# Graph attention turns: side jobs spread over slots, two xT buffers, a shifted second turn, and two logit passes moved a turn ahead

**Trace summary.** One profiled execution on the slowest core, in us unless ns is written; L12 is line 12 of the kernel. 1 busy time (PEld: TensorE's weight loads), 2 busy tenths in 40 slices (PEclk: granted clock), 3 DMA queues, 4 the chain that ended last, 5 costly groups with the idle time before them and its releaser, 6 DMA issues. The chain is left out here.

```text
span 972.1 us, 15898 instructions
## 1 busy us (share of the span) xinstructions
PE 900.9 (93%) x5080; PEld 682.8 (70%) x5080; DVE 690.1 (71%) x1725; ACT 703.2 (72%) x1488; POOL 413.8 (43%) x276
## 2 busy tenths in 40 slices
PE   5798999999999999999999999999999999999965
PEld 3667777676877767677776777767677776768734
DVE  4467676776777678776767877677687767778744
ACT  4677777767778786787877777777777877777632
POOL 1454444453434534453552444445344454445110
PEclk9999999999999999999999999999999999999987
DMA  2333020302222021222202222020222203100000
GB/s 81 88 82 103 5 58 12 86 27 70 55 66 57 1 80 43 66 58 64 59 2 71 53 65 58 24 76 24 69 55 66 58 1 89 35 11 13 11 12 11
DMA packets 63346, 47.75 MB, mean 49 GB/s; under 512 B 2720, under 2 KB 53024, under 8 KB 63264
## 3 DMA queue, kind: packets, MB, share of 16 engines
q1 hardware_dynamic: 62832, 46.15, 17.8%
q10 hardware_dynamic: 432, 0.59, 0.2%
HBM read 41.55 MB, written 5.18 MB: 48 GB/s over the span
## 5 line engine op out<-in xcount | busy, mean ns | idle before, releaser
L848 POOL TENSOR_TENSOR w_lo<-w,w_hi 128x1024 fp32r<-128x1024 f32 x126 | 297.3, 2381 | 388.4 <-DVE w_hi L646 388.4
L375 PE MATMUL score<-adj_r,w_hi 128*128 128x512 f32 x1024 | 313.7, 428 | 4.2 <-DVE w_lo L655 3.0
L614 DVE TENSOR_SCALAR zero_pen<-score 128x512 bf16<-128x512 f32 x256 | 175.6, 686 | 143.3 <-PE score L375 140.9
L375 PE MATMUL score<-adj_r,w_lo 128*128 128x512 f32 x1024 | 277.1, 392 | 0.0
L523 ACT ACTIVATE prob<-neg_h,neg_max 128x512 f32<-128x512 f32 x256 | 184.0, 719 | 120.1 <-DVE neg_max L624 118.1
L534 ACT COPY probT<-flip 128x512 f32<-128x512 f32 x320 | 185.1, 579 | 79.5 <-PE flip L394 78.2
L375 PEld LDWEIGHTS score<-adj_r,w_lo 128*128 128x128 f32 x1024 | 192.8, 188 | 44.1
L375 PEld LDWEIGHTS score<-adj_r,w_hi 128*128 128x128 f32 x1024 | 178.8, 190 | 56.5 <-issue 27.3
L394 PEld LDWEIGHTS flip<-ident,prob 128*128 128x128 f32 x1280 | 159.2, 140 | 70.0 <-issue 30.1
L551 ACT ACTIVATE w<-f_all,f,row_scale 128x512 f32<-128x512 f32 x252 | 200.3, 815 | 2.9 <-DMA f_all<-f_rows_dram 2.9
L624 DVE CUSTOM_DVE_ANT_0 neg_h<-score,zero_pen 128x512 f32<-128x512 f32 x256 | 177.0, 691 | 33.7 <-DVE zero_pen L614 0.6
(11 more groups left out here) (77 smaller groups left out, 736.9 us busy)
## 6 DMA issues: line engine op xcount, KB each, us to landing
adj_sb<-in_adj SPq DMA_DIRECT2D x15, 1024.0 KB, 5.9
f_all<-f_rows_dram SPq DMA_DIRECT2D x60, 256.0 KB, 9.7
xT_sb<-in_xT SPq DMA_DIRECT2D x16, 256.0 KB, 3.1
x_sb<-in_x SPq DMA_DIRECT2D x16, 256.0 KB, 4.5
out<-out_sb SPq DMA_DIRECT2D x16, 256.0 KB, 2.5
f_rows_dram<-f_rows SPq DMA_DIRECT2D x15, 64.0 KB, 1.5
adj_sb<-in_adj ACTq DMA_DIRECT2D x2, 256.0 KB, 6.5
adj_sb<-in_adj SPq DMA_DIRECT2D x2, 256.0 KB, 7.1
```

The costliest lines, as they stand in the source:

```text
L375: mm = nc.tensor.matmul(score[s % RING][:], part[:, b, i * P:(i + 1) * P], adj_r[t.p][:, b, :], start=(part is w_hi[k] and b == 0), stop=( ...
L614: nc.vector.tensor_scalar(zero_pen[s % 2][:], score[s % RING][:], 0.0, -BIG, ALU.is_equal, ALU.mult).then_inc(s_pen, 1)
L848: nc.gpsimd.tensor_tensor(w_lo[h % 2][:, part, :], w[h % 2][:, part, :], w_hi[h % 2][:, part, :].bitcast(F32), ALU.subtract).then_inc(s_lo, 1)
```

**Starting point.**

| | value |
|---|---|
| measured time, median of 3 | 974.89 us (974.78 to 975.32) |
| profiled execution: time, span | 973.87 us, 972.1 us |
| PE (TensorE matmul) busy | 900.9 us, 93% |
| DVE (VectorE) busy | 690.1 us, 71% |
| ACT (ScalarE) busy | 703.2 us, 72% |
| POOL (GpSimd) busy | 413.8 us, 43% |
| granted TensorE clock, mean | 0.989 |

**Reference program.**

```python
support = (x @ weight) -> [H, N, D];  f1 = support . u;  f2 = support . v
w      = leaky_relu(f1[None, :] + f2[:, None])           # per head, 512 x 512
masked = w @ where(row of adj is all zero, 1e-6, adj)
attn   = softmax(where(masked != 0, masked, -inf));  attn = where(masked != 0, attn, 0)
x1     = layernorm(x + tanh(attn @ support + bias + x @ proj_w.T + proj_b))
q, k, v = relu(x1 @ W.T + b)
h      = clip((q @ k.T) * adj, 0, 9e13) - 9e15 * (1 - adj)
out    = layernorm(x1 + softmax(h) @ v)
```

**Patch.** The side jobs of the next graph move to slots 8, 10 and 12 and those of the graph before one slot later; in turn 0 and turn 1 they have lists of their own. xT has two buffers, and its load is issued up to two graphs ahead, behind the wait for sp1; the loads of the first two graphs wait for nothing. In turn 1 the flips of the last three tiles of turn 0, the product with the values, and what follows it stand three or more slots later. Of head 1's four logit passes, blocks 0 and 1 run in slots 18 and 19 of the turn ahead. On VectorE, the block that makes row_scale and f1 stands behind the mask of its slot instead of before it.

```diff
--- before.py
+++ after.py
@@ -40,11 +40,14 @@
 UNITS = {4: 0, 8: 1, 12: 2, 16: 3}
 VALUES = 3
 HEADS = 5
-
-
-LOGITS = {3: ((1, 0), (1, 1), (1, 2), (1, 3)), 4: ((2, 0),), 5: ((2, 1),), 6: ((2, 2),), 7: ((2, 3),),
+SECOND = 1
+SECOND_LATER = 3
+
+
+LOGITS = {3: ((1, 2), (1, 3)), 4: ((2, 0),), 5: ((2, 1),), 6: ((2, 2),), 7: ((2, 3),),
           8: ((3, 0),), 9: ((3, 1),), 10: ((3, 2),), 11: ((3, 3),),
           14: ((H, 0),), 15: ((H, 1),), 16: ((H, 2),), 17: ((H, 3),)}
+NEXT_LOGITS = {18: (1, 0), 19: (1, 1)}
 ROUND = {4: 1, 18: H}
 ROUND_AHEAD = {8: 2, 12: 3}
 ROUND_FREE = {1: -1, 2: 7, 3: 11, H: 15}
@@ -69,12 +72,15 @@
 
 
 
-NEXT_JOBS = {3: "f2", 9: "sp0", 10: "sp1", 11: "f1"}
+NEXT_JOBS = {3: "f2", 8: "sp0", 10: "sp1", 12: "f1"}
 DENSE_JOBS = {4: "o0", 5: "o1", 6: "o2", 7: "o3"}
-PREV_JOBS = {13: "x1t", 15: "q", 16: "k", 17: "v"}
+PREV_JOBS = {14: "x1t", 16: "q", 17: "k", 18: "v"}
+SECOND_PREV_JOBS = {15: "x1t", 17: "q", 18: "k", 19: "v"}
+SECOND_FLIPS = {4: (-3, -2), 5: (-1,)}
+SECOND_COPIES = {4: (-2, -1)}
 FIRST_JOBS = {0: "f2", 1: "f1"}
 SCALAR_JOBS = ("f2", "x1t", "q", "k", "sp0", "sp1", "first_sp0", "first_sp1")
-SECOND_JOBS = {4: "first_sp0", 5: "first_sp1", 7: "f2", 9: "sp0", 10: "sp1", 11: "f1"}
+SECOND_JOBS = {4: "first_sp0", 6: "first_sp1", 7: "f2", 9: "sp0", 11: "sp1", 12: "f1"}
 
 
 class Turn:
@@ -86,6 +92,7 @@
         self.heads = 0 <= g < GRAPHS
         self.prev = 1 <= g <= GRAPHS
         self.dense = 2 <= g <= GRAPHS + 1
+        self.later = SECOND_LATER if g == SECOND else 0
         self.next = g < GRAPHS - 1
         jobs = {}
         if self.next:
@@ -93,7 +100,7 @@
         if self.dense:
             jobs.update(DENSE_JOBS)
         if self.prev:
-            jobs.update(PREV_JOBS)
+            jobs.update(SECOND_PREV_JOBS if g == SECOND else PREV_JOBS)
         self.job = dict(sorted(jobs.items()))
         self.side_base = before.side_base + len(before.job) if before else 0
         self.side = {name: self.side_base + i for i, name in enumerate(self.job.values())}
@@ -112,6 +119,8 @@
     def due_now(self, s, lag):
 
 
+        if self.g == SECOND and s < NB + lag:
+            return (SECOND_FLIPS if lag == LAG_T else SECOND_COPIES).get(s, ())
         return [s - lag] if self.has_tile(s - lag) else []
 
     def tile(self, s):
@@ -174,7 +183,7 @@
 
 
         x_sb = sb("x_sb", [P, NB, F])
-        xT_sb = sb("xT_sb", [P, N])
+        xT_sb = [sb(f"xT_sb{i}", [P, N]) for i in range(2)]
         adj_sb = [sb(f"adj_sb{i}", [P, NB, N]) for i in range(2)]
         adj_r = [sb(f"adj_r{i}", [P, NB, N], F32R) for i in range(2)]
         cap = [sb(f"cap{i}", [P, NB, N], BF16) for i in range(2)]
@@ -239,7 +248,7 @@
         s_uv = sem("w0_u_v_loaded")
         s_weights = sem("weights_loaded")
         s_x = sem("x_loaded")
-        s_xT = sem("xT_loaded")
+        s_xT = [sem(f"xT_loaded{i}") for i in range(2)]
         s_adj = [sem(f"adj_loaded{i}") for i in range(2)]
         s_f2_stored = sem("f2_stored")
         s_f2_all = [sem(f"f2_all_loaded{i}") for i in range(2)]
@@ -307,6 +316,10 @@
             def load(dst, src):
                 sp.dma_start(dst, src).then_inc(s_weights, 16)
 
+            def load_xT(graph):
+                sp.dma_start(xT_sb[graph % 2][:], xT[bass.ds(graph, 1)].rearrange("o f n -> (o f) n"))\
+                    .then_inc(s_xT[graph % 2], 16)
+
             sp.dma_start(wp[:, 0:P], w0).then_inc(s_uv, 16)
             sp.dma_start(uv_row[:, 1, :], v0.broadcast_to([P, P])).then_inc(s_uv, 16)
 
@@ -314,10 +327,8 @@
                 g, q = t.g, 1 - t.p
                 if t.next:
 
-                    if t.heads:
-                        sp.wait_ge(s_side, (t.side["first_sp1"] if g == 0 else t.before.side["sp1"]) + 1)
-                        sp.nop(nofuse=True)
-                    sp.dma_start(xT_sb[:], xT[bass.ds(g + 1, 1)].rearrange("o f n -> (o f) n")).then_inc(s_xT, 16)
+                    if g < 1:
+                        load_xT(g + 1)
 
                     if g < 0:
                         for b in (0, 2):
@@ -349,6 +360,11 @@
                         sp.dma_start(f2_all[q][:, h, :].rearrange("p (b c) -> p b c", b=NB),
                                      f_dram[q:q + 1, :, h, :].broadcast_to([P, NB, P])).then_inc(s_f2_all[q], 16)
 
+                if g + 2 < GRAPHS:
+                    sp.wait_ge(s_side, (t.side["first_sp1"] if g == 0 else t.before.side["sp1"]) + 1)
+                    sp.nop(nofuse=True)
+                    load_xT(g + 2)
+
                 if t.heads:
                     if t.prev:
                         sp.wait_ge(s_y, g)
@@ -416,8 +432,9 @@
                 mm.then_inc(s_heads, 1)
 
             def side_job(t, name):
+                xT_now = xT_sb[t.p if name[:5] == "first" else 1 - t.p]
                 if name in ("f2", "sp0", "sp1"):
-                    pe.wait_ge(s_xT, (t.g + 2) * 16)
+                    pe.wait_ge(s_xT[1 - t.p], ((t.g + 1) // 2 + 1) * 16)
                 if name == "first_sp0":
                     pe.wait_ge(s_weights, weights_loaded)
                 if name == "x1t":
@@ -429,12 +446,12 @@
                     pe.wait_ge(s_side_read, t.side[name])
                 if name == "f2":
                     for b in range(NB):
-                        mm = nc.tensor.matmul(side[b * D:(b + 1) * D, 0:P], w_f[:], xT_sb[:, b * P:(b + 1) * P],
+                        mm = nc.tensor.matmul(side[b * D:(b + 1) * D, 0:P], w_f[:], xT_now[:, b * P:(b + 1) * P],
                                               start=True, stop=True, tile_position=(0, b * D))
                 elif name in ("sp0", "sp1", "first_sp0", "first_sp1"):
                     for b in range(2):
                         at = (2 * int(name[-1]) + b) * P
-                        mm = nc.tensor.matmul(side[:, b * 2 * P:(b + 1) * 2 * P], xT_sb[:, at:at + P], wp[:],
+                        mm = nc.tensor.matmul(side[:, b * 2 * P:(b + 1) * 2 * P], xT_now[:, at:at + P], wp[:],
                                               start=True, stop=True)
                 elif name == "f1":
                     mm = nc.tensor.transpose(side[:, 0:P], f_rows[:], ident[:])
@@ -461,7 +478,7 @@
                     side_job(t, "f2")
                     pe.wait_ge(s_w_f_wide, 1)
                     for h in range(H):
-                        nc.tensor.matmul(f2_wide[h][:], w_f_wide[:, h * P:(h + 1) * P], xT_sb[:],
+                        nc.tensor.matmul(f2_wide[h][:], w_f_wide[:, h * P:(h + 1) * P], xT_sb[0][:],
                                          start=True, stop=True).then_inc(s_f2_wide, 1)
                         if h == 0:
                             side_job(t, "f1")
@@ -476,9 +493,9 @@
                         flip_tile(t, r)
                     if s in t.job:
                         side_job(t, t.job[s])
-                    if s == VALUES and t.prev:
+                    if s == VALUES + t.later and t.prev:
                         head_values(t)
-                    if s == HEADS and t.prev:
+                    if s == HEADS + t.later and t.prev:
                         heads_job(t)
 
         @block.scalar
@@ -558,7 +575,7 @@
             for t in turns():
                 g, q = t.g, 1 - t.p
                 for s in range(SLOTS):
-                    if s == TANH and t.prev:
+                    if s == TANH + t.later and t.prev:
                         act.wait_ge(s_pre, g)
                         nc.scalar.activation(chain, chain, ACT.Tanh).then_inc(s_tanh, 1)
                     for unit, b in LOGITS.get(s, ()):
@@ -593,9 +610,11 @@
                         nc.scalar.activation(scrap[:], adj_sb[q][:, b, :], ACT.Identity,
                                              accum_out=rowsum[:, b:b + 1]).then_inc(s_rowsum, 1)
                     if s == VALUES and t.heads:
-                        for unit, b in LOGITS[s]:
+                        for unit, b in LOGITS[s] if g else tuple((1, b) for b in range(NB)):
                             logits(t, g, t.p, unit, b)
-                    if s == VALUES and t.prev:
+                    if s in NEXT_LOGITS and t.next and t.heads:
+                        logits(t, g + 1, q, *NEXT_LOGITS[s])
+                    if s == VALUES + t.later and t.prev:
                         act.wait_ge(s_value, g)
                         if due(g - 1):
                             act.wait_ge(s_heads, g - 1)
@@ -776,6 +795,27 @@
             for t in turns():
                 g, q = t.g, 1 - t.p
                 for s in range(SLOTS):
+                    if s in ROUND_AHEAD and g >= 0:
+                        round_at(t, ROUND_AHEAD[s])
...
+                    if t.has_tile(s):
...
+                    if t.job.get(s) == "v":
+                        bias_v(t)
                     if s == ROW_SCALE and t.next:
                         if g < 0:
                             for b in (0, 2):
@@ -796,36 +836,15 @@
```

(30 more changed lines are left out.)

**Estimate beforehand.** The prediction took TensorE to bound the kernel where the change acts. From 974.9 us it subtracted 27.5 for bias waits and 4 for turn 0, and added 1.5 for the second turn: 944.9, stated as 945 us, range 940 to 953.

**Outcome.** Change in run time: -1.8%.

The changed kernel took 958.17 us (957.42 to 958.63), against 975.11 us before (974.78 to 976.78): a ratio of 0.9822, 95% interval [0.9805, 0.9839]. It is shorter by 1.8%, in the direction forecast, but by 17 us and not by 30, and 958 lies outside the range of 940 to 953.

The account below looks back on a forecast made before the run.

Parts of the forecast that it names:

- Step 1: In a stretch of the middle, TensorE bounds the kernel: busy 95.55 of 100 us, VectorE 75 and ScalarE 76.
- Step 2: Side jobs sp1 and f1: one slot more between jobs removes nearly all 28.5 us of bias waits; 27.5 us gained.
- 1 us for sp0: Part of the 28.5 us left standing, since sp0 in slot 8 meets the rounding of w_hi on VectorE.
- Step 3: Turn 0: the second xT buffer lifts the held-back loads; f2's 4.9 us wait falls to about 1, gain 4 us.
- Step 4: Shifted second turn: saves 1.7 us of flip waits and 1.2 for w_lo, but idles TensorE; net loss about 1.5 us.
- 4.5 us of idle for w_lo: Second turn: TensorE has almost nothing from the flip at 64.30 until w_lo is split at 69.6; f2 fills 0.4 us.
- Step 5: Two logit passes only move ScalarE work out of a burst TensorE hardly waits for, adding no instruction; counted zero.
- The strongest way to a slower result: Logit passes in slots 18, 19 delay ScalarE; flips wait 2.5 us in 15 turns, near 982 us; slower 0.03.

**Why the prediction was right in its direction and wrong in its size.**

**The main cause.** The change saved what it was meant to save, and gave back about half of it through a move in VectorE's program to which the forecast gave no price. The block of three short operations, row_zero, row_scale and the product that makes f1 for the next graph, went from ahead of the rounding of w_hi to behind it. The rounding releases GpSimd's w_lo, the remainder of the rounding, and row_zero, on four elements per partition, then took 1156 ns instead of 166, ending with GpSimd's running operation. With only row_zero and row_scale put back ahead of the rounding, the kernel took 938.34 us, a ratio to the kernel before of 0.9614, where the whole change as made has 0.9822: 2% of the time, some 18 to 20 us.

**Step 1, TensorE bounds the middle: right.** It was busy 95.55 of the 100 us from 400 to 500 before and 98.69 after, and every wait taken from its program or put into it moved the time of a turn.

**Step 2, the waits of sp1 and f1 for VectorE's bias go with one slot more between the jobs, 27.5 us: right in kind, too small in size.** None of those waits was left. The forecast took the idle time that the profile lists. The price shows in the distance of the jobs: in one turn sp0 to sp1 took 4.77 us and sp1 to f1 4.18 where one slot with such a job takes 3.12 (q to k before), so the two cost 2.7 us there, against 1.48 + 0.78 = 2.26 us listed. With the two row operations put back, the 14 turns took 767.95 us instead of 801.45, 33.5 us less. Not all of this is the price of those two waits: the short waits of the values' product for ScalarE, 0.3 us a turn before, fell from 4.1 to 0.7 us between 100 and 900 us as well, and the forecast had counted nothing for them.

**The step that failed: nothing was put against this gain.** The forecast let nearly all the listed idle time go and kept 1 us for sp0. Its account of the middle had jobs and logit passes, but neither the new order on VectorE, though the change lists it, nor the jobs of the graph before in their new slots. In the changed kernel two new waits stand where none stood in the middle: x1t, the job that transposes x1, for VectorE to read f1 out of the shared tile, 5.4 us listed in 13 turns; and k, for ScalarE to read q out of it, 9.3 us in 15. A turn fell from 57.25 to 56.16 us only. How the two hang together was shown by three runs:

- With row_zero and row_scale made one column at a time, in the same place and beside the same GpSimd operation, they took 0.67 us together instead of 1.32. x1t no longer waited, k still did, and a turn took 55.58 us (950.05 us in all): 0.6 us a turn less, with x1t's wait gone.
- With k and v one slot later and everything else as changed, k no longer waited and x1t still did; a turn took 55.17 us (944.25 us): 1.0 us a turn less, with k's wait gone, for which the profile lists 0.6.
- With row_zero and row_scale ahead of the rounding, both waits went, and a turn took 54.85 us, 1.3 us less. The two savings above come to 1.6 us, so they are not prices that simply add.

How VectorE's delay reaches k can be followed in ScalarE's order. In the changed kernel ScalarE stood idle for 1.58 us until VectorE had its next maximum; with the two operations put back, for 0.23 us. From there it had no gap in the changed kernel until k was copied out. It finished the copy of q at 616.39 us, when TensorE's flips of that slot had ended at 615.84, and k waited; with the two operations put back it finished at 603.25, the flips ended at 603.34, and k did not wait. Asking for k one slot later ended the wait too, with VectorE as late as before. That the new slots of x1t and q, amid ScalarE's four logit passes, are what leaves it no slack is likely, since before the change x1t's result was copied ahead of those passes; no run moved these two jobs alone.

**The mechanism beside GpSimd.** Three things point to GpSimd's operation and not to the place in the program. row_zero ended at 607.01 us, GpSimd's first half of w_lo at about 606.96. Behind the mask but ahead of the rounding it took 0.17 us. And on one element per partition the same operation ran in about 0.14 us beside GpSimd, in the same place. The third also rules out a wait of another kind in that place, since what the program waits for ahead of the operation was the same. What remains unresolved is row_scale, of the same form: it began at 606.92 us, as GpSimd passed from its first half to its second (606.93), and took only 0.16 us. The Trainium skill says, on the page "SBUF — State Buffer", section "SBUF: two separate sides", that VectorE and GpSimd share one pair of ports as an exclusive lock, held for a whole instruction by whichever starts first, and taken by VectorE only in a two-port mode or, against a GpSimd operation that reads SBUF, with two SBUF inputs. The traces agree, in that row_zero lasts to the end of GpSimd's operation, and that the product which makes f1, with one input in PSUM, took 0.17 us beside it. By the Trainium skill's page "Vector Engine (DVE) Microarchitecture Reference", section "Performance modes — why throughput varies by op and dtype", the two-port mode wants source and destination in SBUF and their most major dimension that is not one to be even, or odd with matching sizes. Four elements meet that; whether one element per partition, which leaves no such dimension, falls outside the mode the page does not say, and no run here tried another count.

**Step 3, turn 0 gains 4 us because its loads are no longer held back: right, the size in part by luck.** Turn 0's last tile began 4.4 us earlier, f2 waited 1.8 us and not 4.9. Before, ScalarE stood idle 7.64 us for adj ahead of the copy that f2 waits for; with the loads issued without waiting it did not. In six other profiles with the new turn 0 the tile began only 1.8 to 4.3 us earlier than before.

**Step 4, the shifted second turn costs 1.5 us: right in sign by single traces.** The forecast 4.5 us of idle for w_lo came as 4.4. Turn 1 as changed takes 2.7 us more than before. With turn 1 run like the others it still takes 1.5 us more, so the shift itself costs 1.2 us by these traces, and the two whole times, 956.9 and 958.17 us, don't tell the kernels apart. With the shift kept and the two row operations put back, the stretch took 55.82 us instead of 57.17, 1.35 us less: VectorE's new order costs turn 1 about what it costs any other turn. What the forecast left out besides is the clock. The granted clock fell to 0.50 of full, the lower of TensorE's two levels, from about 64 to 71 us with the shift and from about 66.6 to 70 without it; the kernel before stayed at 1.00. After the idle 4.4 us the first tile's four w_hi matmuls took 2.08 us instead of 1.18. Why the unshifted turn has the fall, with no wait over 1.5 us, was not found.

**Step 5, the two logit passes moved a turn ahead count zero: right.** With all four in slot 3 again the kernel took 958.87 us, and a turn 56.12 us against 56.16; the values' product waited no more in the middle than with the change (0.3 us in all). The strongest way to a slower result, flips waiting at the turn's border behind those passes, did not happen in any run.

**What to carry to other kernels.**

When a change moves work by a slot, go through the order of every in-order engine, the short operations too: a 0.17 us operation that comes to stand behind the one that releases another engine can inherit that engine's running time. Where VectorE and GpSimd work side by side, put VectorE's small SBUF-to-SBUF operations ahead of what starts GpSimd, or give them a form that was seen to run beside it (here one element per partition). Then look at what waits for the engine that now starts later: with the rounding put behind the block, row_zero was fast, yet the kernel took 958.64 us, since the next head's first tile waited 1.58 us for w_lo. And price a wait by the distance between two jobs against an undisturbed pair, not by the listed idle time: here taking away a listed 0.6 us a turn gave 1.0.

**What the runs showed of the hardware that was not expected.**

- A VectorE tensor_scalar of 128x4 elements in SBUF took 166 ns (median of 16) ahead of the GpSimd operation, and 1156 ns (median of 16, 1165 at most) when it started during a GpSimd tensor_tensor of about 2.37 us. Four of 128x1 in the same place took 0.33 us together.
- The kernel before already had one such case: head_scale, a product of two SBUF inputs of 128x16, normally 175 ns, took 2187 ns in turn 1, where it began during w_lo.
- Within 4.4 us without matmuls the granted clock fell from 1.00 to 0.50, and it stayed there for the 5.7 us of work that followed; a tile's four w_hi matmuls took 2.08 us instead of 1.18.
- With turn 1 run like the others the clock fell to 0.50 as well, though TensorE never waited more than 1.5 us: it had worked 3.17 of the six us from 60 to 66.
